# A gated attention kernel: eight experts for every token, or only each token's two, with rows scattered and gathered through DRAM

### What does this kernel compute?

```python
x = L0_attn_x                                    # (1, 4096, 256)
xn = _layernorm(x, axis=-1)
# attention
q = xn @ Wq.T + bq;  k = xn @ Wk.T + bk;  v = xn @ Wv.T + bv
qk = q @ k.T                                     # (4096, 4096)
theta = 0.5 + 0.2 * sigmoid(qk) + 0.15 * tanh(qk) + 0.1 * relu(qk)
s = softmax(theta) @ v @ Wo.T + bo
# experts
gates = softmax(xn @ gate_w.T + gate_b)          # (4096, 8)
top_gates, top_idx = top_k(gates, 2)
expert_out = einsum('bsh,eoh->bseo', xn, expert_w) + expert_b
f = (take_along_axis(expert_out, top_idx) * top_gates).sum(2)
out = x + s * silu(f)
```

### What does the change do?

The experts are computed for the two chosen rows only. In the second block all x stays on chip, the gates of batches of 4 or 2 groups are ordered on VectorE, the row numbers within each expert come from matmuls with a triangle of ones, and GpSimd scatters every normalised row twice into per-expert regions in DRAM, with indirect DMAs (64 of 128 rows). A table of 72 tiles (row and expert) is worked out on VectorE. The third block begins with 7 score chunks, with 36 units of two expert tiles between them (none behind the first two chunks, then 7, 7, 7, 7 and 8): load by table, transpose, split, matmuls with weights taken by table, evict, store. In the remaining chunks GpSimd gathers two result rows for each token, and ScalarE and VectorE weigh them, apply the silu and add x. The buffers for the first 7 entries of the chunk ring take the place of x on chip, so ScalarE waits for all scatters before the first chunk.

```diff
+BATCHES = (4, 4, 4, 2, 2)
+NTILE = 72
+UT = 2
+NU = NTILE // UT
+EARLY = 7
+UNITS = (0, 0, 7, 7, 7, 7, 8)
...
+            @block.gpsimd
+            def _(pool):
+                pool.wait_ge(ew0_in, 16)
+                for n, (k, half) in enumerate(EW_PARTS):
...
+                    pool.wait_ge(ew_in[k], 48 if k == 0 else 16)
+                    nc.gpsimd.tensor_tensor(ew[:, k, half], ew[:, k, half], ew0[:, half], ALU.subtract
+                                            ).then_inc(ew_diff, 1)
+                for n, (k, half) in enumerate(EW_PARTS):
+                    pool.wait_ge(ew_high, n + 1)
+                    nc.gpsimd.tensor_tensor(ew_lo[:, k, half], ew[:, k, half], ew_hi[:, k, half].bitcast(F32), ALU.subtract
+                                            ).then_inc(ew_low, 1)
...
+                for b, end in enumerate(BEND):
+                    pool.wait_ge(slots_done, b + 1)
+                    for tile in range((end - BATCHES[b]) * GT, end * GT):
+                        for n in range(2):
+                            pool.indirect_dma_start(xs_dram[:, :], bass.IndirectOffsetOnAxis(slot[:, tile, n:n + 1], 0),
+                                                    x_all[:, tile, :], None).then_inc(scattered[b], 16)
...
+            @block.sync
+            def _(sp):
+                def load_unit(u):
+                    after(sp, t_ready, u - 1)
+                    for t in range(UT):
+                        i = u * UT + t
+                        row = sp.value_load(table[0:1, 0, i:i + 1], min_val=0, max_val=XROWS - P)
+                        sp.dma_start(xr[:, u % 2, t, :], xs_dram[bass.ds(row, P), :]).then_inc(xr_loaded[u % 2], 16)
+                def store_unit(u):
+                    sp.wait_ge(y_out, u + 1)
+                    for t in range(UT):
+                        i = u * UT + t
+                        sp.dma_start(ys_dram[i * P:(i + 1) * P, :], y_sb[:, u % 2, t, :]).then_inc(y_stored[u % 2], 16)
...
+                for b, n in enumerate(BATCHES):
+                    sp.wait_ge(scattered[b], 16 * 2 * GT * n)
...
+                sp.wait_ge(table_ready, 1)
+                load_unit(0)
+                load_unit(1)
+                for u in range(NU):
+                    if u + 2 < NU:
+                        load_unit(u + 2)
+                    store_unit(u)
+            @block.tensor
+            def _(pe):
+                def transposes(u):
+                    pe.wait_ge(xr_loaded[u % 2], 16 * UT * (u // 2 + 1))
+                    after(pe, t_lo, u - 1)
+                    for t in range(UT):
+                        for k in range(KD):
+                            tr = nc.tensor.transpose(ps_t[:, u % 2, k, t * P:(t + 1) * P],
+                                                     xr[:, u % 2, t, k * P:(k + 1) * P], ident[:])
+                    tr.then_inc(t_ready, 1)
+                def experts(u):
+                    pe.wait_ge(t_lo, u + 1)
+                    after(pe, y_out, u - 1)
+                    for t in range(UT):
+                        i = u * UT + t
+                        col = pe.value_load(table[0:1, 1, i:i + 1], min_val=0, max_val=(E - 1) * D)
+                        n = 0
+                        for k in range(KD):
+                            hi, lo = (a[:, u % 2, k, t * P:(t + 1) * P] for a in (xt2_hi, xt2_lo))
+                            for left, right in passes(hi, lo, *(w[:, k, bass.ds(col, D)] for w in (ew_hi, ew_lo))):
+                                mm = nc.tensor.matmul(ps_y[:, u % 2, t, :], left, right, start=n == 0, stop=n == 3 * KD - 1)
+                                n += 1
+                    mm.then_inc(y_ready, 1)
...
+                for s in range(EARLY):
+                    after(pe, b_done, s - 1)
+                    score(s)
+                    for u in units(s):
+                        if u == 0:
+                            pe.wait_ge(table_ready, 1)
+                            transposes(0)
+                        if u + 1 < NU:
+                            transposes(u + 1)
+                        experts(u)
+            @block.scalar
+            def _(act):
+                def split(u):
+                    act.wait_ge(t_ready, u + 1)
+                    after(act, y_ready, u - 1)
+                    nc.scalar.copy(xt2_hi[:, u % 2], ps_t[:, u % 2]).then_inc(t_hi, 1)
+                def evict(u):
+                    act.wait_ge(y_ready, u + 1)
+                    after(act, y_stored[u % 2], 16 * UT * (u // 2))
+                    nc.scalar.copy(y_sb[:, u % 2], ps_y[:, u % 2]).then_inc(y_out, 1)
...
+                for b in range(len(BATCHES)):
+                    act.wait_ge(scattered[b], 16 * 2 * GT * BATCHES[b])
+                for s in range(EARLY):
+                    if not units(s):
+                        tanh_half(act, s)
+                        tanh_full(act, s)
+                    for n, u in enumerate(units(s)):
+                        if u == 0:
+                            split(0)
+                        if u + 1 < NU:
+                            split(u + 1)
+                        if n == 0:
+                            tanh_half(act, s)
+                        if n == 2:
+                            tanh_full(act, s)
+                        if u > 0:
+                            evict(u - 1)
+                evict(NU - 1)
...
                 @block.gpsimd
                 def _(pool):
-                    def finish(i):
-                        pool.wait_ge(att_done, i + 1)
-                        nc.gpsimd.tensor_tensor(x_in3[:, i % 2], x_in3[:, i % 2], att[:, i % 2], ALU.add).then_inc(y_ready, 1)
+                    def gather(j, q, n):
+                        i = GT * j + q
+                        if j == 0:
+                            for par in range(2):
+                                pool.wait_ge(y_stored[par], 16 * UT * NU // 2)
+                        after(pool, att_done, GT * (j - 1) + q + 1)
+                        pool.indirect_dma_start(yg[:, q, n, :], None, ys_dram[:, :],
+                                                bass.IndirectOffsetOnAxis(y_row[:, i, n:n + 1], 0)).then_inc(yg_loaded[q], 16)
```

More of the change, by code:

```diff
@@ L23 @@
 BANK = 512
-NE = E * D // BANK
 VG = D + E
@@ L27 @@
 RSQRT_MAGIC = float(0x5F3759DF)
+BATCHES = (4, 4, 4, 2, 2)
+BEND = [sum(BATCHES[:n + 1]) for n in range(len(BATCHES))]
+BT = max(BATCHES) * GT
+NTILE = 72
+UT = 2
+NU = NTILE // UT
+REGION = S + P
+SPARE = 8
+XROWS = E * REGION + SPARE * P
 NB = S // GW
@@ L39 @@
 VW = D + 2
+EARLY = 7
+UNITS = (0, 0, 7, 7, 7, 7, 8)
 def after(engine, semaphore, count):
-    if not isinstance(count, int) or count > 0:
+    if count > 0:
         engine.wait_ge(semaphore, count)
[L47 to L55, removed]
 class Steps:
     def __init__(self, engine, semaphore):
-        self.engine, self.semaphore, self.base, self.n = engine, semaphore, 0, 0
+        self.engine, self.semaphore, self.n = engine, semaphore, 0
     def count(self, instruction):
@@ L124, in build @@
[L124 to L131, removed]
@@ new lines, in build @@
+        rank2 = sb("rank2", [P, BT, 1], F32, phase12, "right")
+        equal = sb("equal", [P, BT, E], F32, phase12, "right")
+        rest = sb("rest", [P, BT, E], F32, phase12, "right")
+        first = sb("first", [P, BT, E], F32, phase12, "right")
+        second = sb("second", [P, BT, E], F32, phase12, "right")
+        both = sb("both", [P, 2 * BT, E], F32, phase12, "right")
+        place = sb("place", [P, BT, 2, E], F32, phase12, "right")
+        place_sum = sb("place_sum", [P, BT, 2], F32, phase12, "right")
@@ L136, in build @@
+        batch_sum = sb("batch_sum", [P, E], F32, phase12, "right")
+        before = sb("before", [P, 1, E], F32, phase12, "right")
+        gexp = sb("gexp", [P, BT, E + 1], F32, phase12, "right")
+        gsum = sb("gsum", [P, BT, 1], F32, phase12, "right")
+        ginv = sb("ginv", [P, BT, 1], F32, phase12, "right")
+        ps_x = ps("ps_x", [P, 2, KD, GW], phase12)
+        ps_v = ps("ps_v", [P, GT, BANK], phase12)
         ps_k = ps("ps_k", [P, KD, GW], phase12)
-        ps_v = ps("ps_v", [P, GT, BANK], phase12)
@@ L352, in _ @@
                                                    ).then_inc(w_steps, 1)
+                    nc.vector.tensor_scalar(rev[:, 0, :], idx[:, 0:E], -1.0, float(E), ALU.mult, ALU.add)
+                    nc.vector.tensor_scalar(before[:, 0, :], idx[:, 0:E], float(REGION // P), None, ALU.mult)
                     dve.wait_ge(w_steps, 1)
                     nc.vector.tensor_copy(vg_hi[:, :, D:], gw_f[:]).then_inc(w_steps, 1)
-                    dve.wait_ge(ew0_in, 16)
-                    dve.wait_ge(ew_in[0], 48)
-                    for n in (0, 1):
-                        k, half = EW_PARTS[n]
-                        nc.vector.scalar_tensor_tensor(ew[:, k, half], ew0[:, half], not0[:], ew[:, k, half],
-                                                       ALU.mult, ALU.add).then_inc(w_steps, 1)
```

(272 more changed lines are left out.)

761 lines of the change are left out of this document (297 added, 464 removed).

### What does the profiler show before the change?

The page is one execution under the profiler, slowest core; times in us unless marked ns, Lnnn a source line. Parts: engine busy times, 40 slices in busy tenths (PEclk is TensorE's granted clock), DMA queues, the critical chain, the costliest instruction groups (busy, mean ns, idle before and its releaser), DMA issues.

```text
span 1061.8 us, 19125 instructions
## 1 busy us (share of the span) xinstructions
PE 999.9 (94%) x7442; PEld 957.9 (90%) x7442; DVE 729.0 (69%) x1134; ACT 577.9 (54%) x663; POOL 614.1 (58%) x308
## 2 busy tenths in 40 slices
PE   2799999999677999999999999999999999999978
PEld 1688888888567999999999999999999999999978
DVE  3978777777468666677666667766666776666674
ACT  1322221221135767676676766667676667767654
POOL 2220000000005888888888888888888888888850
PEclk9799999999889999999999999999999999999989
DMA  9222112211200001101010100101011010100001
GB/s 292 85 80 79 59 60 79 79 69 40 69 7 14 22 6 46 30 22 51 1 50 6 46 31 20 51 2 51 6 46 31 21 51 2 51 6 26 31 6 35
DMA packets 37662, 46.67 MB, mean 44 GB/s; under 512 B 3923, under 2 KB 29012, under 8 KB 37204
## 3 DMA queue, kind: packets, MB, share of 16 engines
q1 hardware_dynamic: 36128, 44.58, 12.9%
q10 hardware_dynamic: 1460, 1.06, 0.3%
HBM read 28.85 MB, written 16.78 MB: 43 GB/s over the span
## 4 chain that ended last, share of the span: by engine, by line
PE 90%; DVE 4%; DMA 2%; ACT 2%; issue 1%; POOL 1%; ACTq 0%; SPq 0%; POOLq 0%; DVEq 0%
PE ps_s L751 34%; PE ps_e L459 16%; PE ps_o L770 12%; PE ps_o L771 11%; PE ps_o L772 11%; PE ps_v L437 2%; PE ps_k L448 2%; DMA gw<-in_gate_t 2%; ACT th L811 1%; DVE th L882 1%; PE ps_x L146 1%; DVE ring L894 1%; DVE zmax L879 1%; ACT ps_s L829 1%; DVE acc L605 0%
## 5 line engine op out<-in xcount | busy, mean ns | idle before, releaser
L908 POOL TENSOR_TENSOR ring<-ring,top_z 128x1024 f32<-128x1024 f32 x120 | 289.8, 2416 | 251.8 <-ACT top_z L833 251.8
L914 POOL TENSOR_TENSOR p_lo<-ring,p_hi 128x1024 fp32r<-128x1024 f32 x120 | 289.1, 2409 | 105.6 <-ACT p_hi L825 105.6
L751 PE MATMUL ps_s<-xq_hi,k_hi 128*128 128x256 f32 x1024 | 295.4, 288 | 23.0 <-DVE ring L894 15.8
L770 PE MATMUL ps_o<-vals,p_hi 128*128 128x258 f32 x1024 | 292.7, 286 | 3.9 <-DVE att L845 3.1
L751 PE MATMUL ps_s<-xq_lo,k_hi 128*128 128x256 f32 x1024 | 293.1, 286 | 0.0
L751 PE MATMUL ps_s<-xq_hi,k_lo 128*128 128x256 f32 x1024 | 292.8, 286 | 0.0
L771 PE MATMUL ps_o<-vals,p_hi 128*128 128x256 f32 x1024 | 290.1, 283 | 0.0
L772 PE MATMUL ps_o<-vals,p_lo 128*128 128x258 f32 x1024 | 289.8, 283 | 0.0
L894 DVE SCALAR_TENSOR_TENSOR ring<-ps_s,th 128x1024 f32<-128x1024 f32 x128 | 156.6, 1223 | 153.7 <-ACT ps_s L829 153.7
L751 PEld LDWEIGHTS ps_s<-xq_hi,k_hi 128*128 128x128 f32 x1024 | 199.4, 195 | 25.3 <-issue 20.4
L825 ACT CAST p_hi<-ring 128x1024 fp32r<-128x1024 f32 x128 | 134.5, 1051 | 122.4 <-PE ps_o L772 122.4
(11 more groups left out here) (127 smaller groups left out, 1031.9 us busy)
## 6 DMA issues: line engine op xcount, KB each, us to landing
xn_t_scratch<-st_hi SPq DMA_DIRECT2D x16, 256.0 KB, 2.0
xn_t_scratch<-st_lo SPq DMA_DIRECT2D x16, 256.0 KB, 2.2
silu_gate_scratch<-g_sb SPq DMA_DIRECT2D x16, 256.0 KB, 2.2
xq_hi<-xn_t_scratch SPq DMA_DIRECT2D x16, 256.0 KB, 2.6
xq_lo<-xn_t_scratch SPq DMA_DIRECT2D x16, 256.0 KB, 2.9
x_in<-in_x SPq DMA_DIRECT2D x32, 128.0 KB, 2.0
g_in<-silu_gate_scratch SPq DMA_DIRECT2D x32, 128.0 KB, 2.2
out_y<-x_in SPq DMA_DIRECT2D x32, 128.0 KB, 1.7
```

Source lines behind the costliest of these rows:

```text
L751: mm = nc.tensor.matmul(ps_s[:, buf, kt, :], left, right, start=n == 0, stop=n == 3 * KD - 1)
L770: nc.tensor.matmul(o[:, 0:VW], hi, v[:, 0:VW], start=begin, stop=False, skip_group_check=True)
L908: nc.gpsimd.tensor_tensor(ring[:, d % RING], ring[:, d % RING], top_z[:, d // CPB % 2].broadcast_to([P, KPC, GW]), ALU.subtract).then_inc( ...
L914: nc.gpsimd.tensor_tensor(p_lo[:, e % PBUF], ring[:, e % RING], p_hi[:, e % PBUF].bitcast(F32), ALU.subtract).then_inc(p_lo_done, 1)
```

### What were the times without the change?

| | |
|---|---|
| profiled execution | 1063.6 us, span 1061.8 us |
| TensorE matmuls busy | 999.9 us, 94% |
| VectorE busy | 729.0 us, 69% |
| GpSimd busy | 614.1 us, 58% |
| ScalarE busy | 577.9 us, 54% |
| chain that ended last | TensorE 90%, VectorE 4%, DMA 2%, ScalarE 2% |
| its largest lines | scores L751 34%, weighted values L770 to L772 34%, experts L459 16% |
| mean granted TensorE clock | 0.978 |

### What happened to the run time?

Slower: a run takes 12.8% more time than it did.

The changed kernel takes 1200.09 us (median of four runs, 1198.1 to 1203.91) beside 1064.96 us of the kernel before: a ratio of 1.1276, 95% interval 1.1244 to 1.1308. It is 135 us slower, far outside the forecast range. The profiled execution took 1203.91 us, span 1202.0 us.

A forecast was written before the change was run, and what follows sets the result against it. TensorE was the limit before the scores; the new work is a chain of latencies that delays chunk 7. The 1065 us before plus 41 us, rounded down for the fill early chunks hide, gave 1102 us, range 1050 to 1140.

The forecast's parts named there:

- The change is judged by when score chunk 7 starts: Start of score chunk 7: near 314 us before, 355 us after, 41 us later; the rest, some 748 us, the same.
- The matmuls that go are no measure of the gain: TensorE: about 175 us of dense expert matmuls go, about 50 us of matmuls and 20 us of transposes come back.
- Groups without experts end near 120 us: Second block: the x, key and value groups, now without experts, should end near 120 us.
- Scatters at 1.2 us each end near 160 us, first loads by 170 us: GpSimd: 64 scatters behind the expert weight splits, guessed at 1.2 us, end near 160; tile table and first loads 170 us.
- Units do not overlap their loads: 36 expert units: SyncE issues the load of unit u+1 behind a store that needs the transposes of unit u.
- A unit takes 4.9 us: Each expert unit: transposes 0.6, split 0.59, eviction 0.57, load 2.0, about 1.1 allowed; 36 times 175 us.
- allowance for SyncE: In each expert unit: about 1.1 us allowed for register loads, issues and semaphores.
- ScalarE term: In each expert unit on ScalarE: split 0.59 us and eviction 0.57 us.
- 10 us forecast for the tanh blocks: Stretch of the expert units: 10 us for the tanh blocks between them, added to the units' 175 us.
- Gathers fit on GpSimd: Steady part: GpSimd works 4.8 of each 5.75 us step; four gathers in eight steps fit at up to about 1.8 us each.

### Why the forecast had the side right and the size wrong

The forecast was slower, 1102 us in a range of 1050 to 1140. The measured outcome, 1064.96 to 1200.09 us, has one main cause: SyncE issues the loads of the expert units (36 units of two tiles of 128 rows, between score chunks 2 and 7) behind stores that wait for evictions, and each of these evictions stands on ScalarE behind the split of the unit that was just loaded and transposed. So the units pay about 7.08 us each, one after the other. With only the stores put one place later in SyncE's queue the kernel took 1091.5 us; with the loads at fixed addresses as well, and not at addresses read from the table (the experts then see other rows), 1069.9 us.

- **The change is judged by when score chunk 7 starts: right.** It was forecast to start at 314 us before and 355 us after, 41 us later. Its first tanh came at 317.90 before and at 450.05 us after, 132.2 of the 140.2 us between the spans. What lies behind it was held to be equal; it grew by 8 us (743.9 to 752.0 us), where the forecast had even rounded down. The steady part of it is not the place, since TensorE runs 1674 matmuls in 200 us in both. 6.9 of the 8 us lie behind the first tanh of the last chunk (52.4 us to the end before, 59.3 us after), where the chain of waits now also goes through the weighing of the gathered rows; which part of it costs them is open.
- **The matmuls that go are no measure of the gain: right.** About 175 us of dense expert matmuls were to be replaced by some 70 us. But TensorE's busy time fell by 30 us only (999.9 to 970.0). With the stores later and the loads at fixed addresses, where the units ran at a granted clock of 0.97 and not 0.66, it was 924.3 us; so the low clock holds some 46 of the 75 us that are missing, and the rest is open. The saving did not reach the total: in the units TensorE waited 110.9 us for loads.
- **Groups without experts end near 120 us: right.** The last row counts were ready at 117.8 us.
- **Scatters at 1.2 us each end near 160 us, first loads by 170 us: somewhat short.** The scatters ran on GpSimd from 75.6 to 173.5 us, without a wait that the profile shows, and the first unit's transposes came at 193.2 us. They follow each other every 1.27 us, close to the guess, but after 7 to 9 of them there is a longer pause, eight times in all, six of 2.0 us, one of 2.65 and one of 4.5; beyond the usual 0.30 us these pauses are 17 us together. Then the tail of chunk 0, the table on VectorE (180.8 to 189.2 us) and the first loads take 20 us where 10 were allowed. This step is 23 us of the 92 us by which the start of chunk 7 was missed (447.1 us, where 355 was forecast).
- **Units do not overlap their loads: right, and the main cause.** The chain was read from the queue order: load, transposes, split, eviction, store, next load. Putting the stores one place later in SyncE's queue, with nothing else changed, took 108.6 us away.
- **A unit takes 4.9 us: the step that failed, by its allowance for SyncE.** The terms of one unit were transposes 0.6, split and eviction 1.16, load 2.0 and "about 1.1 that I allow for register loads, issues and semaphores". Measured: transposes 1.13, ScalarE 1.1, load 2.0, SyncE 2.8, together 7.08 us. The load and the ScalarE term held. The transposes were priced at the rate of before, where one took 280 ns in the mean at a granted clock of 0.97 (24 to 240 us); in the units one took 407 ns at 0.66, which is 0.53 us more for a unit. The allowance for SyncE, which had no row, was 1.7 us short, and 36 times that is 61 us. SyncE needs 0.86 us for the two stores that stand ahead, and then 0.8 and 1.1 us until the two loads, whose addresses come from the table, are issued. With fixed addresses in place of the table's, and the stores where they were, the kernel took 1162.7 us, 37.4 us less. The 10 us forecast for the tanh blocks between the units did not come on top: 36 times 7.08 us is already 255 us, and the units took 254 us to the start of chunk 7. The page "DMA: Bandwidth & Descriptors" of the Trainium skill ("Latency and other measured facts") gives about 0.6 us as the floor of a `tensor_load`, the read of a table entry into a register. Here these reads took 0.26 to 0.51 us (72 of them, median 0.27), less than that, and the measurement decides; with the address arithmetic and the issue one load comes to 1.1 us all the same (269.23 to 270.34 us between two issues).
- **Gathers fit on GpSimd: right.** 0.98 us each, below the bound of 1.8, and the steady rate did not change.

The upper end of the range, 1140 us, came without a working. It leaves 38 us above the sum, 1.06 us for each unit, less than the 1.7 us that SyncE's term was short; a term that is multiplied by 36 and has no row needs a bound of its own. With 2.8 us in the place of 1.1 the same sum gives 1102 + 36 x 1.7, about 1163 us. The transposes add 19 us, the later first unit 23 us and the stretch behind chunk 7 8 us, and the 10 us for the tanh blocks fall away: about 1203 us.

### What carries over to other kernels?

In an in-order queue that both loads and stores, a store that waits for a result should stand behind the loads that can already go: putting the stores one place later was worth 108.6 us here. Before work is cut into small units, write down the chain of one unit from one use of a buffer to the next and multiply it by their number; the work that is saved does not matter while that chain is longer. Price every issue in it: from one issue to the next, a load with an address from the table took about 1.1 us, one with a fixed address 0.5 us. The rule "Overlap DMA with compute" of the same Trainium skill page "DMA: Bandwidth & Descriptors" ("Rules for kernel authors": issue early, wait late) agrees with the trace, and here the number of units in flight decided it: with one unit in each turn of the chain a unit took 7.0 us, with two 4.0 us (252 and 144 us for 36).

### What did the runs show of the hardware?

- Indirect DMAs of 128 rows of 1 KB occupy GpSimd for 0.96 us and follow each other every 1.27 us. Among the 64 scatters there are eight longer gaps, each after 7 to 9 of them, six of 2.0 us, one of 2.65 and one of 4.5, with no wait that the profile shows. GpSimd's timeline in the scatter stretch:

```profile
106.55 0.97 POOL L423 DMA_INDIRECT expert_rows_scratch<-x_all,slot  x1 [0.30 <-issue]
107.82 0.96 POOL L423 DMA_INDIRECT expert_rows_scratch<-x_all,slot  x1 [0.30 <-issue]
110.81 0.96 POOL L423 DMA_INDIRECT expert_rows_scratch<-x_all,slot  x1 [2.03 <-issue]
```

  What the gaps are was not tried. The gathers, which stand between other work of GpSimd, do not show it (0.16 us idle ahead of one).
- TensorE's granted clock was low where TensorE waited for loads in every unit: 0.66 on average over the units, a mean of its two levels 1.2 and 2.4 GHz (0.50, that is 1.2 GHz, from 265.0 to 268.3 us, behind a wait of 4.3 us), with transposes of 407 ns. It was 0.89 with the stores later (317 ns) and 0.97 with fixed addresses as well (291 ns). With fixed addresses alone it stayed at 0.64, though the wait for loads fell from 110.9 to 75.2 us. In the changed kernel the wait on loads is so paid twice, as time and as slower transposes behind it, which lie in the chain.
